# Streaming the normalisation and query projection of twelve of sixteen batches through the attention loop

**Profile.** The page is one execution under the profiler, slowest core; times in us unless marked ns, Lnnn a source line. Parts: engine busy times, 40 slices in busy tenths (PEclk is TensorE's granted clock), DMA queues, the critical chain, the costliest instruction groups (busy, mean ns, idle before and its releaser), DMA issues.

```text
span 315.5 us, 8454 instructions
## 1 busy us (share of the span) xinstructions
PE 257.3 (82%) x2454; PEld 191.4 (61%) x2454; DVE 223.0 (71%) x622; ACT 147.5 (47%) x403; POOL 142.1 (45%) x225
## 2 busy tenths in 40 slices
PE   2587458899989988987995799873999999999960
PEld 1155213445545544444552498873999999999960
DVE  7866645899999898696687355752777777767740
ACT  2578623354554544343443566531654444444420
POOL 3463020165425744445533527456455555645540
PEclk9999987999999999799598589996999999999995
DMA  7999700000000111101102541023344232200000
GB/s 195 234 355 359 231 2 0 2 3 1 2 2 30 40 36 36 38 34 48 39 21 86 140 121 54 28 86 121 107 135 123 56 87 56 70 25 21 27 7 0
DMA packets 22380, 24.14 MB, mean 77 GB/s; under 512 B 3695, under 2 KB 19506, under 8 KB 22208
## 3 DMA queue, kind: packets, MB, share of 16 engines
q1 hardware_dynamic: 18848, 17.05, 19.0%
q0 software_dynamic: 2784, 6.43, 5.8%
q10 hardware_dynamic: 704, 0.13, 0.2%
HBM read 16.23 MB, written 8.91 MB: 80 GB/s over the span
## 4 chain that ended last, share of the span: by engine, by line
PE 76%; issue 9%; DVE 5%; ACT 5%; another core or an unknown queue 1%; POOL 0%; DVEq 0%; ACTq 0%; POOLq 0%
PE ps_B L1260 11%; PE ps_A L1260 11%; PE ps_O L1139 11%; PE ps_Y L1275 5%; PE ps_B L1108 5%; PE ps_O L1275 5%; PE ps_B L1169 3%; PE ps_A L1085 3%; PE ps_B L1117 3%; PE ps_Y L1150 3%; PE ps_A L1051 2%; ACT sb_pT L555 2%; PE ps_Y L1197 2%; PE ps_B L1244 2%; PE ps_A L1090 2%
## 5 line engine op out<-in xcount | busy, mean ns | idle before, releaser
L449 POOL DMA_INDIRECT out_dram<-sb_early,sb_k x39 | 40.8, 1045 | 45.9 <-DVE sb_early L969 44.2
L786 DVE TENSOR_REDUCE sb_top<-ps_A 128x16 f32<-128x1024 f32 x32 | 39.0, 1220 | 10.9 <-PE ps_A L1090 8.5
L1260 PE MATMUL ps_B<-sb_early 128*128 128x128 f32 x304 | 39.1, 284 | 7.1 <-issue 7.1
L1260 PEld LDWEIGHTS ps_B<-sb_early 128*128 128x128 f32 x304 | 37.2, 199 | 7.4 <-issue 7.3
L1260 PE MATMUL ps_A<-sb_early 128*128 128x128 f32 x320 | 40.9, 283 | 0.6 <-ACT sb_early L611 0.6
L390 POOL DMA_INDIRECT routed_rows<-sb_xr,sb_pos x32 | 32.9, 1027 | 16.3 <-issue 6.9
L1260 PEld LDWEIGHTS ps_A<-sb_early 128*128 128x128 f32 x320 | 39.0, 199 | 1.0 <-ACT sb_early L611 0.8
L555 ACT ACTIVATE sb_pT<-ps_B 128x512 f32<-128x512 f32 x64 | 33.0, 602 | 8.6 <-PE ps_B L1126 8.6
L958 DVE SCALAR_TENSOR_TENSOR sb_qT<-ps_A,sb_b1T,sb_qT 128x128 f32<-128x128 f32 x80 | 22.6, 344 | 19.3 <-ACT sb_qT L618 6.3
L401 POOL TENSOR_SCALAR sb_neg<-sb_mv 128x2 f32<-128x2 f32 x16 | 3.8, 238 | 68.5 <-DVE sb_mv L807 68.4
L618 ACT ACTIVATE sb_qT<-ps_A,sb_b1T 128x128 f32<-128x128 f32 x80 | 23.0, 368 | 24.3 <-PE ps_A L1260 24.2
(11 more groups left out here) (167 smaller groups left out, 468.1 us busy)
## 6 DMA issues: line engine op xcount, KB each, us to landing
sb_k<-routed_rows SPq DMA_DIRECT2D x39, 132.0 KB, 2.2
sb_w<-in_L_ffn_w_dram SPq DMA_DIRECT2D x4, 1024.0 KB, 11.2
sb_xr<-in_x_dram SPq DMA_DIRECT2D x4, 512.0 KB, 6.7
sb_w<-in_L_ffn_w_dram SPq DMA_DIRECT2D x4, 512.0 KB, 9.9
routed_rows<-routed_rows SPq DMA_DIRECT2D x8, 132.0 KB
routed_rows<-sb_pad_rows SPq DMA_DIRECT2D x7, 132.0 KB, 5.5
out_dram<-sb_early,sb_k POOLq DMA_INDIRECT x39, 2.5
sb_ctx_sb<-in_ctx_dram SPq DMA_DIRECT2D x1, 512.0 KB, 4.5
```

What stands on the lines that cost most here:

```text
L449: pool.indirect_dma_start(out_rows, bass.IndirectOffsetOnAxis(ap=fr[:, k, 2 * D:2 * D + 1].bitcast(I32), axis=0), fo[:, k, :], None, bound ...
L786: dve.tensor_reduce(top[:, b % 2, t, :], psA[:, :].rearrange("p (h k) -> p h k", k=C), AX.X, ALU.max).then_inc(a_max, 1)
L1260: last = pe.matmul((up_bank, gate_bank)[c](k)[:, f * P:(f + 1) * P], w_1s[:, k, o:o + P], fxT[:, k, :], start=True, stop=True)
```

**Timings so far.**

| | before |
|---|---|
| median of 3 runs | 318.39 us (316.6 to 321.2) |
| profiled execution, its time | 317.24 us |
| its span in the trace | 315.5 us |
| TensorE matmul busy | 257.3 us (82%) |
| VectorE busy | 223.0 us (71%) |
| ScalarE busy | 147.5 us (47%) |
| GpSimd busy | 142.1 us (45%) |
| mean granted TensorE clock | 0.928 |

**Task.**

```python
# x (16, 256, 128), ctx (16, 64, 128), mask (256, 64); 16 heads of 8; 8 experts, hidden 512
h = layernorm(x)
q = split_heads(h @ wq + bq); k = split_heads(ctx @ wk + bk); v = split_heads(ctx @ wv + bv)
scores = einsum('bhqd,bhkd->bhqk', q, k) / sqrt(8)
scores = where(mask == 0, -1e9, scores)
x = x + tanh(g_xattn) * (merge_heads(softmax(scores) @ v) @ wo + bo)
h = layernorm(x)
top1 = argmax(softmax(h @ router_w + router_b))
for i in range(8):
    a, g = split((h @ w1[i]) + b1[i])
    out = out + where(top1 == i, (a * sigmoid(g)) @ w2[i] + b2[i], 0)
x = x + tanh(g_ffn) * out
```

**Patch.** Two pairs (four batches) are prepared ahead of the loop. In round i of the loop, ScalarE normalises batch i + 5 (both tiles), TensorE turns batch i + 4 into the right half of score bank 1, ScalarE copies it out, TensorE projects batch i + 3 into the right half of score bank 0, ScalarE copies the queries out and GpSimd makes their bf16 copy. First-layer statistics go by four tiles, those of tiles 16 to 31 in rounds 0 to 3. Keys are made in two halves of eight batches, those of the second half partly in the loop's first round. The bias products move behind the first scores and write `psO`. The zeroing of `v_st` moves from VectorE to GpSimd, and the loop begins at round -1 instead of -2.

```diff
+    NF = 4
+    FP = NF // 2
+    SG = 4
+    KB = B // 2
...
-        FIRST, LAST = -2, B + 3
+        FIRST = -1
+        def streamed(b):
+            return NF <= b < B
+        def turned_by(b):
+            return FP + b - NF + 1
+        def in_pair(b):
+            return b // 2 + 1 if b < NF else turned_by(b)
...
+            pool.memset(v_st[:, :, :, :], 0.0).then_inc(v_zero, 1)
+            def queries(b):
+                pool.wait_ge(q_ready, in_pair(b))
+                pool.tensor_copy(qm[:, b, :], qT[:, b, :]).then_inc(qm_pool, 1)
+            for c in range(4):
+                rstd(c)
+            add_bias(0)
+            for i in range(0, B):
+                if 0 < i < B - 1:
                     rstd_2(i - 1)
+                if 1 <= i <= 4:
+                    rstd(3 + i)
+                if has(i + 1):
+                    add_bias(i + 1)
+                if streamed(i + 3):
+                    queries(i + 3)
...
+            def normalize_rows(b):
+                act.wait_ge(rstd_ready, 2 * (b * TB // SG + 1))
+                act.wait_ge(t_psum, turned_by(b) - 2)
+                for k in range(TB):
+                    t = TB * b + k
+                    act.activation(xh[:, b % 2, k, :], xr[:, t, 0:D], ACT.Identity, bias=nmr1[:, t:t + 1],
+                                   scale=rstd1[:, t:t + 1]).then_inc(xh_act, 1)
+            def rows_out(b):
+                act.wait_ge(t_psum, turned_by(b))
+                act.wait_ge(q_psum, turned_by(b) - 2)
+                act.activation(turned[:, b % 2, 0:S], psB[1][:, S:2 * S], ACT.Copy).then_inc(t_evac, 1)
+            def queries_out(b):
+                act.wait_ge(q_psum, turned_by(b))
+                act.activation(qT[:, b, :], psB[0][:, S:2 * S], ACT.Identity, bias=b_q[:, 0:1]).then_inc(q_ready, 1)
...
                     exps(i)
                 if has(i - 3) and logits_at[i - 3] == i:
                     logits_out(i - 3)
+                if streamed(i + 3):
+                    queries_out(i + 3)
                 if has(i - 2):
                     turn2_out(i - 2)
+                if streamed(i + 4):
+                    rows_out(i + 4)
                 if has(i - 2) and logits_at[i - 2] == i:
                     logits_out(i - 2)
                 if has(i - 1):
                     norm2(i - 1)
                 if has(i + 1):
                     shifts(i + 1)
+                if streamed(i + 5):
+                    normalize_rows(i + 5)
...
+                if i == FIRST:
+                    queries(1)
+                    biases()
...
+                if i == FIRST:
+                    for h in range(1, HG):
+                        keys4(1, h)
+                    for h in range(HG, H2):
+                        keys8(1, h)
+                    output_bias()
+                    statistics(3)
+                if 0 <= i < 4:
+                    statistics(4 + i)
...
+            def turn_rows(b):
+                pe.wait_ge(xh_act, 2 * turned_by(b))
+                pe.wait_ge(p_ready, G * (b - 4) + 2)
+                for k in range(TB):
+                    last = pe.transpose(psB[1][:, S + k * P:S + (k + 1) * P], xh[:, b % 2, k, :], ident[:, :])
+                last.then_inc(t_psum, 1)
+            def project_rows(b):
+                pe.wait_ge(t_evac, turned_by(b))
+                pe.wait_ge(p_ready, G * (b - 3) + 1)
+                pe.matmul(psB[0][:, S:2 * S], w_q[:, :], turned[:, b % 2, 0:S], start=True, stop=True).then_inc(q_psum, 1)
...
+                if streamed(b + 2):
+                    pe.wait_ge(q_ready, turned_by(b + 2))
+                if streamed(b + 3):
+                    pe.wait_ge(t_evac, turned_by(b + 3))
+                pe.wait_ge(q_ready, in_pair(b))
+                pe.wait_ge(k4_ready, HG * (b // KB + 1))
...
+            turn_in(0)
+            project_values(0)
+            project(0)
+            turn_in(1)
+            project_values(1)
+            project_values(2)
             pe.wait_ge(mask_evac, 1)
+            pe.wait_ge(k_evac, 2)
+            maxima(0, 0)
+            project(1)
+            project_values(3)
...
                 if has(i - 3) and logits_at[i - 3] == i:
                     logits(i - 3)
+                if streamed(i + 3):
+                    project_rows(i + 3)
                 if has(i - 2):
                     turn2(i - 2)
+                if streamed(i + 4):
+                    turn_rows(i + 4)
                 if has(i + 1):
                     maxima(i + 1, 1)
```

More of the change, by code:

```diff
@@ L221, in gated_xattn_moe @@
             sem(n) for n in ("ctx_psum", "ctx_evac", "ctx_evac1", "shift_zero", "mask_dve", "mask_psum", "mask_evac"))
-        k_psum, k_evac, k4_ready, k8_ready = (
-            sem(n) for n in ("k_psum", "k_evac", "k4_ready", "k8_ready"))
+        k_psum, k_evac, k4_ready, k8_act, k8_dve = (
+            sem(n) for n in ("k_psum", "k_evac", "k4_ready", "k8_act", "k8_dve"))
+        one_ready, qm_pool = sem("one_ready"), sem("qm_pool")
         v_psum, v_ready, v_zero, wv_swapped = sem("v_psum"), sem("v_ready"), sem("v_zero"), sem("wv_swapped")
@@ L406, in rstd_2 @@
                 pool.tensor_tensor(nmr2[:, par, :], neg2[:, :], rstd2[:, par, :], ALU.mult).then_inc(rstd2_ready, 1)
[L408 to L413, removed]
-                    rstd_2(i - 1)
+            for c in range(4):
+                rstd(c)
+            add_bias(0)
+            ready, sent = 0, 0
+            for i in range(0, B):
+                if 0 < i < B - 1:
+                    rstd_2(i - 1)
+                if 1 <= i <= 4:
[4 more added lines that the diff above has]
+                    queries(i + 3)
                 for n, (b0, b_end) in enumerate(GROUPS):
@@ L422, in _ @@
                     room -= 1
[L423 to L426, removed]
+                if i == 5:
                     pool.wait_ge(w_big, W_BIG)
@@ L516, in queries, with keys, keys8 @@
                 act.activation(qT[:, 2 * j:2 * j + 2, :].rearrange("p b s -> p (b s)"),
-                               psA[:, (j % 2) * 512:(j % 2 + 1) * 512], ACT.Identity, bias=b_q[:, 0:1]).then_inc(q_ready, 1)
-            def keys8(h):
-                act.wait_ge(k_evac, 1)
+                               (psA, psO)[j % 2][:, 0:512], ACT.Identity, bias=b_q[:, 0:1]).then_inc(q_ready, 1)
+            def queries_out(b):
+                act.wait_ge(q_psum, turned_by(b))
+                act.activation(qT[:, b, :], psB[0][:, S:2 * S], ACT.Identity, bias=b_q[:, 0:1]).then_inc(q_ready, 1)
+            def keys(c):
+                act.wait_ge(k_psum, c + 1)
+                act.activation(kT[:, KB * c:KB * c + KB, :].rearrange("p b c -> p (b c)"), psA[:, c * 512:(c + 1) * 512],
+                               ACT.Identity, bias=b_k[:, 0:1]).then_inc(k_evac, 1)
+            def keys8(c, h):
+                act.wait_ge(k_evac, c + 1)
                 act.wait_ge(const_dve, 4)
-                act.activation(k8[:, :, h, :], kT[:, :, :], ACT.Copy, scale=head8[:, h:h + 1]).then_inc(k8_ready, 1)
+                act.activation(k8[:, KB * c:KB * c + KB, h, :], kT[:, KB * c:KB * c + KB, :], ACT.Copy,
+                               scale=head8[:, h:h + 1]).then_inc(k8_act, 1)
             act.wait_ge(ctx_psum, 2)
@@ L528, in _ @@
             act.wait_ge(wk_sem, 32)
-            act.wait_ge(k_psum, 1)
-            act.activation(kT[:, :, :].rearrange("p b c -> p (b c)"), psA[:, :], ACT.Identity, bias=b_k[:, 0:1])\
-                .then_inc(k_evac, 1)
+            keys(0)
+            for h in range(3):
+                keys8(0, h)
+            normalize(0)
+            keys8(0, 3)
+            keys(1)
             act.wait_ge(wqk_sem, 32)
-            keys8(0)
-            normalize(0)
+            turn_out(0)
             normalize(1)
[L536 to L549, removed]
+            values_in(0)
+            queries(0)
+            turn_out(1)
+            values_in(1)
+            values_in(2)
+            queries(1)
+            values_in(3)
+            for h in range(4):
+                keys8(1, h)
+            act.wait_ge(w_in, W_IN)
+            act.activation(tanh_g[:, :], gates[:, :], ACT.Tanh).then_inc(tanh_done, 1)
             def exps(i):
                 need(act, pv_done, i)
+                if i == 0:
+                    act.wait_ge(k4_ready, 2 * HG)
+                    act.wait_ge(k8_dve, H2)
                 for g in range(G):
@@ L569, in logits_out @@
                 act.wait_ge(lg_psum, b + 1)
+                if streamed(logits_at[b] + 3):
+                    act.wait_ge(q_psum, turned_by(logits_at[b] + 3))
                 act.activation(lg_raw[:, TB * b:TB * (b + 1), :].rearrange("p t e -> p (t e)"), psB[0][:, 0:TB * E], ACT.Copy)\
@@ L576, in turn2_out @@
                 need(act, lg_psum, b - 1)
+                if streamed(b + 6):
+                    act.wait_ge(t_psum, turned_by(b + 6))
                 act.activation(h2T[:, b % 2, :], turn2_bank(b)[:, 0:S], ACT.Copy).then_inc(t2_evac, 1)
```

(107 more changed lines are left out.)

74 lines of the change are left out of this document (17 added, 57 removed).

**After the run.** Run time went down by 5.0%.

| | before | after |
|---|---|---|
| median of 10 runs | 316.98 us (315.55 to 321.2) | 301.55 us (298.79 to 304.3) |
| profiled execution, its time | 317.24 us | 302.46 us |
| its span | 315.5 us | 300.4 us |
| mean granted TensorE clock | 0.928 | 0.943 |

The ratio is 0.950 (95% interval 0.946 to 0.954): 5% faster.

The account below looks back on a forecast made before the run. The prediction took the preparation ahead of the loop, then TensorE filling nearly all of each 7.1 us batch, as the bound. It summed 318.4 - 25 + 13 to about 306 us and predicted 305 us, range 297 to 314.

Parts of the forecast that it names:

- first exponentials: Start of the attention loop: the first batch's exponentials were estimated at 27 us, against 52.32 us before.
- start of the loop earlier: Ahead of the loop: two of eight pair steps, half the keys and no bias work remain, bringing exponentials 25 us earlier.
- given back in the loop: Twelve streamed batches cost 10 us at 0.8 us each, and VectorE's statistics some 3 us more, 13 us in all.
- after the loop: Expert part behind the loop: it starts when the loop ends, so time saved ahead of the loop reaches the end.
- TensorE's share of a round: Each of twelve streamed batches adds two transposes and a 256-column projection to TensorE, some 0.8 us.
- ScalarE's further way to the same: Two normalisations of 0.48 us stand between a shift and the next exponentials: another way to the same 0.7 us or so.
- VectorE's statistics: 1.7 us of statistics in each of the first four rounds, where VectorE is nearly full: some 3 us more.
- The rival: Streamed hops and borrowed score banks close a cycle; rounds grow 2.2 us, time 320 us; slower by over 2%: chance 0.05.

**Why the prediction was right.**

The change to four batches ahead and twelve in the loop was forecast at 305 us (297 to 314) and measured at 301.55 us, 5.0% faster. The main cause is that the loop over batches starts 24.9 us earlier (its first exponentials at 27.4 instead of 52.3 us), and that the loop, where TensorE and VectorE are nearly full, gives back 11.0 us for the work it takes in.

| us | forecast | measured |
|---|---|---|
| first exponentials | 27 | 27.4 |
| start of the loop earlier | 25 | 24.9 |
| given back in the loop | 10 + 3 = 13 | 11.0 |
| after the loop | 0 | -1.3 |

The terms of the forecast add up to 306.4 us from a median of 318.4 us, which three executions gave; ten gave 317.0 us. This 1.4 us, 2.0 us less given back and 1.3 us less behind the loop make up the difference to 301.55 us. Both large terms held in size. Their parts held in part only, as follows.

**The start.** The forecast took the 25 us as one sum from the stages that remain. The size held. Its parts came out of kernels that change one part each:

| kernel | first exponentials | median time, ratio |
|---|---|---|
| before | 52.3 us | 317.0 us |
| reordering alone (all eight pairs ahead, keys, biases and constants in the new order) | 46.6 us | 310.9 us, 0.981 |
| kernel before, with the work of six pairs left out | 35.8 us | 299.2 us, 0.949 |
| the change | 27.4 us | 301.6 us, 0.950 |
| the change, all streamed work left out | 26.3 us | 293.7 us (290.2 to 295.9), 0.931 |

So the reordering of keys, biases and constants alone is 5.7 us of the start and 6.2 us of the time (ratio 0.975 to 0.987). Streaming on top of it brings the start forward by 19.2 us, nearly the 19.7 us of six pairs at the 3.28 us that a pair took ahead of the loop, and shortens the time by another 9.4 us. The forecast held them in one sum and didn't say that two fifths of the gain need no streaming. The two help each other: beside eight pairs the keys and bias products are mostly hidden (5.7 us); with two pairs they are what the first maxima wait for, and the new order is worth 8.4 to 9.6 us.

**TensorE's share of a round.** It was forecast that two transposes and a 256-column projection add 0.8 us to each of twelve rounds. The trace has 0.22 + 0.53 = 0.75 us, and the twelve rounds behind the first grew by 8.1 us, 0.67 us each. The forecast's bound for the transposes, half of 1.09 us, was a loose one: the four transposes took 1.09 us in the first pair of the kernel before and 0.63 us in its later pairs. With the streamed matmuls left out, three quiet rounds, all at a granted clock of 1.00, went from 7.61 to 7.02 us each, where a round with no streamed work takes 6.85 us, and the time went to 295.1 us. Over the nine rounds in which the clock was 1.00 in every kernel compared, leaving out the matmuls took away 6.2 us and leaving out all streamed work 6.5 us. TensorE is the main term of what was given back. The other 0.17 us of a quiet round went only with the statistics, the evacuations and the copies together. The chain shows the statistics (four of 0.22 us and their aggregation) before the reciprocal on which the output projection waits; the others were not separated from them.

**ScalarE's further way to the same.** The forecast held it possible that the two normalisations of 0.48 us, between a shift and the next exponentials, cost 0.7 us a round as well. They lie beside TensorE's work and don't add to it: with ScalarE's normalisations left out, three quiet rounds took 22.74 us instead of 22.84 us, and the time was 299.6 us, ratio 0.946 against 0.950 with overlapping intervals.

**VectorE's statistics.** They were forecast at 3 us more in the first four rounds. The interval between the first two batches' exponentials grew by 3.0 us, but only 1.3 us of it went when all streamed work was left out. The next four grew by 2.0 us together, and by 0.6 us where the streamed matmuls were left out and the statistics stayed. So the statistics cost some 2 us at most, not 3: this term was sized too high, and a cost that the sum didn't have took its place. That the first interval grew by 3.0 us all the same is luck. The other 1.7 us of the first interval stand behind the second half of the keys, seven instructions of VectorE ahead of the maxima of the second batch, and 1.3 us of them are the lower clock that follows.

The chain of the changed kernel behind the first exponentials, and the windows of TensorE (length, busy, granted clock, DMA share, GB/s):

```profile
26.07 1.27 DVE sb_k L785 x3
...
27.87 0.79 DVE sb_stats L758 x4
...
29.06 1.12 DVE sb_top L838
...
31.13 3.20 PE ps_O L1223 x32
...
26.00:28.60 2.60, 0.65 (x12) 1.00 1.02 387
...
31.00:34.30 3.30, 3.30 (x38) 0.57 1.07 354
34.30:37.00 2.70, 2.70 (x43) 1.00 1.05 320
```

TensorE was busy for 0.65 of the 2.6 us from 26.0 us on, waiting for VectorE, and from 31.0 to 34.3 us its granted clock was 0.57, near the lower of the two levels (1.2 and 2.4 GHz). The 32 value matmuls took 3.20 us there and 1.86 us in the round at full clock: 1.3 us. With all streamed work left out they took 3.14 us at the same place, at a clock of 0.56, so this loss isn't the streamed work's. The Trainium skill, page "TensorE: Matmul & The Clock Gate", Part 1, says that the throttled state is the default and that activity releases it; this trace agrees, since the fall follows the thin stretch and the clock is 1.00 again behind 3.3 us of full work.

**What it would have taken to be slower.** The rival was a round that grows by 2.2 us because the streamed hops borrow score banks on which the next scores wait. No round but the first grew by more than 1.3 us. The wait for a borrowed bank did occur: in the first round TensorE stood 2.0 us before the first streamed turning, until ScalarE had read the score bank. It cost nothing that shows, since the maxima of the second batch were waiting for VectorE until 30.2 us anyway, and with the streamed matmuls left out that interval was 9.87 us against 9.82. In the whole loop the projection waited so once more, for 0.3 us. In the quiet rounds neither waits, and TensorE's only long waits are for VectorE's output (1.0 us in three rounds).

**What stays open.** By the traces the streamed work costs 10.6 us in the loop (129.8 against 119.2 us). The ratios of whole times, 0.950 and 0.931, say about 6 us, because two of the four executions without streamed work took 295.85 us and two 290.9 us on average; the shorter ones agree with the traces. The longer ones ran at a mean granted clock of 0.928 against 0.941 and 0.945. Why the clock of later rounds (8 to 12 us each) differs between kernels and between executions isn't known, and this is what limits every figure here below some 4 us that rests on whole times. Why the part behind the loop is 1.3 us shorter was not looked into; the profiled executions of the other kernels have it between 141.1 and 144.9 us, so it may be no more than scatter.

**What to carry to other kernels.**

A preparation stage can leave the loop's busiest engine idle: ahead of the loop TensorE waited 0.9 to 1.8 of the 3.3 us of a pair, while ScalarE was busy for 3.0 us of it. Feeding such a stage through the loop trades its period (here 3.3 us a pair) for its work on the engine that fills the loop (here 2 x 0.75 us). Read both from the rows, and the gain is about their difference: 1.8 us a pair, 11 us for six pairs as an estimate from these rows, where 9.4 us were measured. Look at what else stands ahead of the loop at the same time: it is hidden as long as the long stage is there, and becomes the bound when that stage goes. When the order of an engine is redone, keep a multi-engine hand-over (statistics, deviation, normalisation) at least two stages ahead of its use; placed right ahead of it, it cost 4.4 us a pair here.

**What the runs showed that I had not expected.**

The zeroing of `v_st` moved from VectorE to GpSimd, and the keys' first step (their first matmul, at 8.1 us) still began no earlier. The timeline of the changed kernel shows VectorE's conversion of 128x8 elements, which takes 0.16 us in the kernel before with six pairs' work left out, lasting as long as GpSimd's memset:

```profile
3.80 3.51 POOL L377 MEMSET sb_v_st<- 128x4096 f32 x1
3.88 3.45 DVE L742 CAST sb_rev_expert<-sb_rev_int 128x8 f32<-128x8 int32 x1 [0.61 <-POOL sb_xr L375]
```

In the kernel before, the same memset ran on VectorE for 3.47 us and GpSimd's short instructions beside it kept their times:

```profile
1.73 3.47 DVE L658 MEMSET sb_v_st<- 128x4096 f32 x1 [1.73 <-PEq L1315]
...
2.68 0.13 POOL L355 IOTA sb_region_int<- 128x8 int32 x1
```

So VectorE finished nothing for 3.45 us either way. The conversion and the memset ended together at 7.3 us, in all six traces of kernels with the memset on GpSimd, and the context copy behind them ended at 7.97 us against 7.94 us before. The Trainium skill, page "GPSIMD Engine Reference", section "Specifications", says that GpSimd shares its interfaces to SBUF with VectorE and that they contend when VectorE's instruction runs in a mode with two ports or has two inputs in SBUF; the trace agrees that one stood while the other wrote, but no run here separated the cause. It cost little in this kernel, because the context's own turning ended only at about 6.7 us.
